# Language-model tower: vector and tensor work reordered at the end of the set-up and at the head of block 1

## What was changed

Three places. In the set-up VectorE takes block 0's first mix tile out (`layer_stats`) ahead of a gate multiply, and normalises it ahead of the low half of weight quad 3. TensorE reduces the flag's sums before the last tap look-up and no longer after it, and reads the flag before it transposes the last normalised tile, not after. At the head of block 1, VectorE's `add_taps(2, 1)` moves from ahead of everything to behind the second `layer_stats` of block 1, and the first `layer_stats` comes ahead of block 2's first silu and gate. Block 1 is written out for that, so the loop of VectorE starts at block 2. GpSimd's order is not touched.

```diff
@@ set-up, VectorE
             part_lo(2)
+            layer_stats(0, 0, 0)
             looked_gate(1, 1)
-            layer_stats(0, 0, 0)
+            layer_norm(0, 0, 0)
             part_lo(3)
-            layer_norm(0, 0, 0)
             layer_stats(0, 0, 1)
@@ blocks, VectorE
-            add_taps(2, 1)
-
             def conv_and_norm(n, slot_b, slot_n, conv, more):
                 b, m = n - 1, n + 1
-                if conv:
+                if isinstance(n, int) and n == 1:
+                    layer_stats(n, slot_n, 0)
                     silu(m, 0)
                     gate(m, 0)
-                layer_stats(n, slot_n, 0)
-                if conv:
+                    layer_stats(n, slot_n, 1)
+                    add_taps(m, 1)
+                    h_lo(m, 0)
                     silu(m, 1)
-                    h_lo(m, 0)
-                layer_stats(n, slot_n, 1)
+                else:
...
                 layer_norm(n, slot_n, 0)
                 if conv:
                     gate(m, 1)
...
-            with dve.Fori(0, NB - 3) as b:
...
+            conv_and_norm(1, 0, TT, True, True)
+            activations(1, True)
+            with dve.Fori(0, NB - 4) as b:
...
@@ set-up, TensorE
             turn_xn(2)
-            look_up(1, 3)
             pe.wait_ge(low_squared, LOW_QUADS)
             pe.wait_ge(h1_done, TT - 1)
             nc.tensor.matmul(pm[0][0:1, 0:LOW_QUADS], ones[:, :], low_sq[:, :], start=True, stop=True).then_inc(low_reduced, 1)
-            turn_xn(3)
+            look_up(1, 3)
             pe.wait_ge(low_known, 1)
             no_low = pe.value_load(low_flag[0:1, 0:1], min_val=0, max_val=1)
+            turn_xn(3)
             look_up_gate(1, 3)
```

More of the change, by code:

```diff
@@ L909, in _ @@
                     add_taps(2, 0)
-            add_taps(2, 1)
             def conv_and_norm(n, slot_b, slot_n, conv, more):
                 b, m = n - 1, n + 1
-                if conv:
+                if isinstance(n, int) and n == 1:
+                    layer_stats(n, slot_n, 0)
                     silu(m, 0)
                     gate(m, 0)
-                layer_stats(n, slot_n, 0)
-                if conv:
+                    layer_stats(n, slot_n, 1)
+                    add_taps(m, 1)
+                    h_lo(m, 0)
                     silu(m, 1)
-                    h_lo(m, 0)
-                layer_stats(n, slot_n, 1)
+                else:
+                    if conv:
+                        silu(m, 0)
+                        gate(m, 0)
+                    layer_stats(n, slot_n, 0)
+                    if conv:
+                        silu(m, 1)
+                        h_lo(m, 0)
+                    layer_stats(n, slot_n, 1)
                 layer_norm(n, slot_n, 0)
@@ L961, in activations @@
                         add_taps(n + 2, 1)
-            with dve.Fori(0, NB - 3) as b:
[L964 to L967, removed]
+            conv_and_norm(1, 0, TT, True, True)
+            activations(1, True)
+            with dve.Fori(0, NB - 4) as b:
+                slot_b = dve.snap(((b + 1) % 2) * TT)
+                slot_n = dve.snap((b % 2) * TT)
+                conv_and_norm(b + 2, slot_b, slot_n, True, True)
+                activations(b + 2, True)
             for n in (NB - 2, NB - 1):
```

## The program it belongs to

```python
h = rms_norm(rms_norm(emb_table[ids]) * norm_weight @ proj.T)         # 8192 x 512
x = layernorm(h) @ w_in.T ; xi, gate = split(x)                       # 1024 channels each
xc = causal_conv(xi, conv_w, 4 taps) + conv_b
h = h + (silu(xc) * D * silu(gate)) @ w_out.T                         # the mix
q = clip(round(layernorm(h) @ W1.T / 0.1), int16)                     # 2048 channels
h = h + gelu(q * 0.1) @ W2.T
```

## Baseline

| | |
|---|---|
| median of 3 runs | 1301.29 us (1298.37 to 1306.05) |
| the profiled execution | 1297.6 us, span 1295.8 us |
| granted TensorE clock, mean | 0.999 |
| PE busy | 1280.8 us, 99% of the span |
| DVE busy | 830.3 us, 64% |
| ACT busy | 603.4 us, 47% |
| POOL busy | 493.9 us, 38% |
| up, down and mix matmuls (L1051, L1069, L1027) | 444.8, 444.6, 336.5 us |

### One profiled run, no edit

The page is one execution under the profiler, slowest core; times in us unless marked ns, Lnnn a source line. Parts: engine busy times, 40 slices in busy tenths (PEclk is TensorE's granted clock), DMA queues, the critical chain, the costliest instruction groups (busy, mean ns, idle before and its releaser), DMA issues.

```text
span 1295.8 us, 15928 instructions
## 1 busy us (share of the span) xinstructions
PE 1280.8 (99%) x5879; PEld 578.8 (45%) x5879; DVE 830.3 (64%) x920; ACT 603.4 (47%) x622; POOL 493.9 (38%) x500
## 2 busy tenths in 40 slices
PE   8999899999999999999999999999999999999998
PEld 3444344444444444444444444444444444444444
DVE  4887957667585666758666675866657586663321
ACT  3878254362725427272543727345272634527061
POOL 1132653435455244544524353452525444240100
PEclk9999999999999999999999999999999999999999
DMA  9733994949779495977949597694949869580200
GB/s 375 304 114 128 256 265 114 274 149 244 206 195 269 112 236 188 241 216 180 283 106 254 172 235 227 170 284 110 268 154 243 228 166 247 146 219 0 49 16 34
DMA packets 242414, 248.75 MB, mean 192 GB/s; under 512 B 190675, under 2 KB 190803, under 8 KB 240342
## 3 DMA queue, kind: packets, MB, share of 16 engines
q0 software_dynamic: 45440, 163.60, 41.1%
q1 hardware_dynamic: 196950, 84.85, 29.3%
HBM read 183.63 MB, written 19.67 MB: 157 GB/s over the span
## 4 chain that ended last, share of the span: by engine, by line
PE 89%; DMA 3%; DVE 3%; ACT 2%; issue 1%; POOL 1%; SPq 1%; DVEq 0%; ACTq 0%
PE py L1069 32%; PE pf L1051 32%; PE pm L1027 24%; DMA w1t<-in_L_attn_w_in_dram 1%; DMA h_t<-th 1%; PE pf L1087 1%; ACT a_t L603 1%; ACT act L612 1%; ACT a_t L608 0%; DVE zbuf L789 0%; DVE zbuf L764 0%; ACT h_t L568 0%; SPq L330 0%; DVE zbuf L769 0%; PE pm L989 0%
## 5 line engine op out<-in xcount | busy, mean ns | idle before, releaser
L1051 PE MATMUL pf<-xn_t,w1t 128*128 128x512 f16 x2048 | 444.8, 379 | 0.1
L1069 PE MATMUL py<-w2t,a_t 128*128 128x512 f16 x2048 | 444.6, 379 | 0.0
L1027 PE MATMUL pm<-wot,h_t 128*128 128x512 f16 x1536 | 336.5, 380 | 3.4 <-DVE h L810 3.4
L834 DVE TENSOR_TENSOR a_t<-act,a_t 128x1024 f16<-128x1024 f32 x128 | 156.3, 1224 | 238.2 <-ACT act L612 238.1
L1051 PEld LDWEIGHTS pf<-xn_t,w1t 128*128 128x128 f16 x2048 | 200.3, 98 | 242.0 <-ACT a_t L603 0.8
L1069 PEld LDWEIGHTS py<-w2t,a_t 128*128 128x128 f16 x2048 | 200.4, 98 | 241.6
L789 DVE TENSOR_TENSOR zbuf<-zbuf,tapbuf 128x1024 f32<-128x1024 f32 x168 | 205.5, 1223 | 70.6 <-DMA tapbuf<-tap_rows,ids 66.2
L400 POOL DMA_INDIRECT tapbuf<-tap_rows,ids x168 | 201.8, 1201 | 93.5 <-DVE zbuf L789 51.0
L1027 PEld LDWEIGHTS pm<-wot,h_t 128*128 128x128 f16 x1536 | 150.6, 98 | 185.9 <-DVE h L810 3.9
L586 ACT ACTIVATE th<-zbuf 128x1024 f32<-128x1024 f32 x56 | 59.0, 1053 | 247.8 <-DVE zbuf L789 138.3
L603 ACT ACTIVATE a_t<-pf 128x1024 int16<-128x1024 f32 x128 | 130.6, 1020 | 87.5 <-PE pf L1051 87.4
(11 more groups left out here) (123 smaller groups left out, 513.1 us busy)
## 6 DMA issues: line engine op xcount, KB each, us to landing
out_dram<-out_sb SPq DMA_DIRECT2D x64, 256.0 KB, 5.6
a_t<-in_L_ffn_W_dram SPq DMA_DIRECT2D x6, 1024.0 KB, 7.1
w1t<-in_L_attn_w_in_dram SPq DMA_DIRECT2D x4, 1024.0 KB, 16.4
tapbuf<-tap_rows,ids POOLq DMA_INDIRECT x168, 6.1
h<-in_L_attn_conv_w_dram SPq DMA_DIRECT2D x1, 2048.0 KB, 12.9
a_t<-in_L_attn_w_out_dram SPq DMA_DIRECT2D x2, 1024.0 KB, 24.4
tap_rows<-w2t SPq DMA_DIRECT2D x4, 512.0 KB, 12.1
xn_t<-act SPq DMA_TRANSPOSE x120, 4.2
```

The lines of the kernel that those rows point to most:

```text
L834: nc.vector.tensor_tensor(a_t[:, 1, 2 * p:2 * p + 2, :], act32[:, p % 2, :, :], a_t[:, 0, 2 * p:2 * p + 2, :], ALU.subtract).then_inc(a_lo ...
L1027: mm = nc.tensor.matmul(pm[t % 2][:, :], h_t[:, s, k, t * P:(t + 1) * P], wot[:, w, k, :], start=(k == 0 and s == w), stop=(k == KI - 1 an ...
L1051: mm = nc.tensor.matmul(pf[p % 2][:, j, :], w1t[:, w, k, cols], xn_t[:, s, k, :], start=(k == 0 and w == s), stop=(k == KD - 1 and (w, s) ...
L1069: mm = nc.tensor.matmul(py[t % 2][:, :], a_t[:, s, k, tile], w2t[:, w, k, :], start=(k == 0 and s == w), stop=(k == KF - 1 and (s, w) == p ...
```

## Measured

The kernel now needs 0.69% more time.

| | before | after |
|---|---|---|
| median of 7 runs each | 1300.32 us (1298.37 to 1306.05) | 1308.92 us (1306.90 to 1316.56) |
| profiled execution, span | 1297.6, 1295.8 us | 1308.92, 1307.1 us |
| granted TensorE clock, mean | 0.999 | 0.993 |
| PE busy | 1280.8 us | 1281.6 us |
| DVE, ACT, POOL busy | 830.3, 603.4, 493.9 us | 830.4, 601.8, 487.6 us |

The change made the kernel slower: ratio after to before 1.0069, 95% interval 1.0044 to 1.0093. The median is 8.6 us above before, and above the range that was given. The engines' busy times hardly differ; the time is in waits.

The account below looks back on a forecast made before the run. TensorE, 99% busy, was taken as the bound: 0.7 us gained at the set-up, swallowed by the later wait, and block 1 between -2 and +2 us, likeliest about 1 us below 1301.3, so 1300.3 us, range 1295.5 to 1304.5.

Parts of the forecast that it names:

- The way to the other side: Block 1: the new TensorE wait is longer than reckoned and TensorE leaves it slowly, 3 to 4 us lost, 1305 us.
- the wait in the mix: Block 1, before the third mix tile: the 3.38 us wait goes, and the down product starts near 140 instead of 145.63.
- the wait comes back before the third down tile: Block 1: TensorE waits some 5 us before the third down tile and resumes about where it was before.
- the chain: Block 1: add_taps(2,1) ends near 135.4, the gate gather is issued near 136.6, the first finish ends near 159.
- the gate gather's landing: Tile (2,1): the gather takes 6.1 us to land, as the tap rows, so the gate multiply stands near 142.
- the slow clock: Block 1, behind the new TensorE wait: a slow stretch may cost 1.6 us again.
- the set-up's gain: Set-up: the normalised tile comes about 1.1 us sooner, 0.7 us net, swallowed by the later wait in block 1.

## Review

### Why the prediction was wrong

The forecast was about 1 us less than before, within half a per cent, in 1295.5 to 1304.5; measured were 8.6 us more, ratio 1.0069 (1.0044 to 1.0093). The way to the other side that the forecast named, a longer wait that TensorE comes out of slowly, is what happened, at more than twice the 3 to 4 us that it was given.

**The main cause.** Moving the three tap adds of tile (2,1) behind block 1's second `layer_stats` delays the gathers that GpSimd issues behind them, in order. They then run beside the second transposing DMA of tile (2,0) and the next one on SyncE's list, the gate gather of tile (2,1) takes 12.3 us to land, and VectorE idles 9.83 us for it. TensorE waits 14.63 us before the third down tile, where before it had waited 3.38 us in the mix. With the adds alone moved forward again, ahead of the silu, that wait was 4.78 us and the kernel took 1299.40 us beside 1300.16 of before. With the gate gather alone issued ahead of the other gathers the kernel took 1308.37 us beside 1299.49: the gate rows landed in 4.7 us, and the next gather, of the first rows of tile (2,2), took 11.9 us in their place.

**Right: the wait in the mix goes.** The forecast was that the 3.38 us would go and the down product start near 140. It started at 137.90, from 145.63.

**Right in kind: the wait comes back before the third down tile.** The forecast named the chain: late tap adds, then a late gate gather as GpSimd works in order, then a late first finish, which frees the bank. All of it is in the trace, the gather's issue at 136.09 (forecast 136.6) included. That number was in part luck: the adds ended at 133.7, not 135.4, and the gather went out 2.4 us behind them, not 1.2, as the last of three tap gathers stood ahead of it.

**Wrong in size: the gate gather's landing.** This is the step that failed. It was priced at 6.1 us, the median of the tap rows. It took 12.3 us, and 12.1 with the head of the change alone. The gate multiply stood at 148.38, not near 142 (136.6 and 6.1 make 142.7), the first finish at 165.77, not near 159, and TensorE's wait was 14.63 us, not about 5. What doubled it was the transposes in flight with it: with SyncE's transposes held until the gate multiply was done, and the same gathers ahead of it, the gather landed in 6.3 us, 5 us of DMA traffic ran at 315 GB/s, not 111, and TensorE took up the third down tile at 160.83, not 166.51. The forecast had 159 for that. The median was a poor price for one transfer at one moment: the gate gathers of the kernel before have a median of 5.1 us and a longest of 15.3. But the landing is not the whole of the loss: with the transposes held the kernel still took 1305.96 us beside 1299.49 (ratio 1.0044, 1.0023 to 1.0065), above the forecast's range, with a wait of 8.69 us and a slow stretch behind it. The Trainium skill, page "DMA: Bandwidth & Descriptors", section "Issuing engines are not separate DMA queues", says that DMAs started by different engines run on the same 16 DMA engines and interleave. The trace agrees: beside the gathers a transpose of tile (2,0) took 11.8 us, where the one ahead of them took 3.2.

**Wrong in size: the slow clock.** Forecast were 1.6 us for the work behind the new wait. The granted clock fell to 0.50 (1.2 GHz) in the long idle time and was still there for the first work after it: two tiles took 16.36 us where the two ahead of the wait took 13.98, so 2.4 us. The Trainium skill, page "TensorE: Matmul & The Clock Gate", section "What's actually happening", has an idle TensorE fall to 1.2 GHz; the trace agrees after 14.63 and 4.78 us. After 3.38 us the granted clock was 0.50 in one execution (12.22 us for 48 matmuls) and 1.00 in another (10.53 us).

**Wrong: the set-up's gain and where it goes.** The forecast had 0.7 us, swallowed by the later wait. The up product of block 0 started 2.5 us earlier (89.54, from 92.04). From a look-up near 61 us to that product it is 30.4 us in both kernels with the old set-up and 27.9 us in all six with the new one. The stretch from block 0's up product to block 1's took 93.43 us with the old set-up and 93.17 us with the new one, so nothing was swallowed: VectorE's and GpSimd's chains begin earlier too. The size was missed on GpSimd. The forecast's 1.1 us is how much earlier VectorE's `layer_stats` came (63.49, from 64.62). GpSimd's first add for the layer norm, which follows it, had taken 2.14 us beside VectorE's split of a weight (L745); beside the gate multiply, which reads one input from PSUM, it took 0.19 us, so the normalised tile came 3.0 us earlier (66.30, from 69.27), and TensorE's transpose of it 2.2 us. The Trainium skill, page "SBUF — State Buffer", section "Who interferes with whom", says that a VectorE instruction with two SBUF inputs contends with a GpSimd instruction that reads SBUF; the trace agrees with its 2.14 and 0.19 us.

**How the loss adds up in the traces.** The head stretch, from the start of block 0's up product to block 1's, grew by 11.96 us (93.17 - 81.21), and 2.5 us came back in the set-up, which leaves 9.5: the third down tile started 7.0 us later than before, and the slow clock took 2.4 us. Held transposes took 6.0 us off the head, 93.17 to 87.17. The early tap adds took off 9.95, to 83.22. The gate gather landed in 6.3 and 6.2 us in these two kernels, so the 4 us between them are, by estimate, the lateness of the adds alone; as only one of the two holds the transposes, that isn't shown. The profiled spans differ by 11.3 us; 1.45 us of the rest is one wait of TensorE for ScalarE at 647 us, which no run here was made to explain. Such waits, of up to 2.1 us, stand in other traces too, at other places.

**What stays open.** Why the transposes slowed these gathers and not others. Their order isn't it: in the kernel before, a gather issued 0.26 us behind a transpose landed in 5.5 us, and in the changed kernel a tap gather issued 0.05 us ahead of one took 12.1 us. Nor is shown what the head would be worth without such slow transfers, since the run with the gate gather first and the transposes held (1309.08 us beside 1300.16) only moved them.

### What to carry to other kernels

A wait that ends on one bank may only hide the next: before taking it away, compute when the following buffer comes free, and whether the engine that frees it has less to do. When an instruction moves, follow what is issued behind it on the in-order queues, and look at which transfers will then be in flight together; put the slow ones of its kind in the trace (here up to 15.3 us) beside the median when you price a transfer that an engine will wait for. A GpSimd duration read beside one VectorE instruction need not hold beside another.

### What the runs showed of the hardware

- Gathers of 128 rows of 1024 f32 beside transposing DMAs took 12.3, 12.1 and 11.9 us to land (whole change, its head alone, gate gather first). With the transposes held they took 6.3 and 5.2 us. But beside transposes they also took 6.2 us (early tap adds) and, in the kernel before, 6.0 and 5.5 us, so a transpose in flight doesn't always slow them.
- The DMA engines' busy share says little of how much moves: 1.19 at 111 GB/s with the transposes, 0.91 at 315 GB/s without.
- The same 3.38 us wait of TensorE led to a slow stretch of 1.7 us in one execution and to none in another.
- GpSimd's add of a 128x1 column took 2.14 us beside VectorE's two-input split of a weight and 0.19 us beside a multiply with one input in PSUM.
